# Cross attention in a four-block transformer kernel: value products of one unit in every step instead of two units in every second step

## The chip, the cores and the metric

The kernel runs on one core of a Trainium2 chip. The metric is the device time of one execution in microseconds. The engines are named as in the profile: PE is TensorE (PEld its weight loads), DVE is VectorE, ACT is ScalarE, POOL is GpSimd, SP is SyncE, which only issues transfers here.

## The reference

Four blocks work one after the other on x (32 images of 100 tokens with 128 channels). Blocks 0, 1 and 3 contain a cross attention against a context of 1444 tokens per image, with 16 heads of 8 channels. Cut to what matters:

```python
def mha(q, k, v):                       # q (B, 100, 128), k and v (B, 1444, 128), H = 16
    scores = jnp.einsum('bqhd,bkhd->bhqk', qh, kh) / jnp.sqrt(d)
    attn = jax.nn.softmax(scores, axis=-1)
    out = jnp.einsum('bhqk,bkhd->bqhd', attn, vh)
    return out.reshape(B, Nq, C)

kv = context @ kv_w + kv_b              # blocks 1 and 3: of the normalised context
k, v = jnp.split(kv, 2, axis=-1)
x = x + mha(q, k, v) @ cross_o_w + cross_o_b
```

Around it stand self attention, projections, an MLP, and in block 2 an attention with a mixture of experts.

## The kernel before, in words

build() runs the stages one after the other; cross_attend (L753) is run three times, as cross0, cross1 and cross3. Cross1 and cross3 are "normed": they also normalise the context themselves, with statistics on VectorE (L1200, L1207, L1210), the scaling on GpSimd (normalise, L954), and transpositions on TensorE (turn, L1048). All engines run the same loop over periods, one per image b, of NU = 24 steps u each, and only semaphores tie them together. One period works on several images at once: scores and values of image b, maxima of image b + 1, value projection of b + 2, key projection and transposition of b + 3.

A unit is one of 24 parts of an image's attention: one of 12 chunks of 128 context tokens, for one half of the heads. Its work:

- **maxima** (L1029): eight bf16 matmuls into one of two buffers; VectorE reduces them (L1226) to block maxima. The maxima of step u wait for the reduction of step u - 2 (max_done).
- **scores** (L1073): the same products again with the shift included, into two banks of a ring of three; the ring also takes the projections and transpositions (bank_empty, L1004). So scores wait for the exponentials that read these banks before.
- **exponentials** (L1167) on ScalarE, two of 128x400 per unit (L1173), into one of PROBS = 4 buffers; they wait for the values of four units before (pv_done).
- **values** (L1088): four fp32 matmuls (L1095, each recorded as two), added up in PSUM bank SUM over the 24 units of an image. Unit 0 starts the sum anew, and so waits until VectorE has read the sums of the image before (sums_read, L1090). It reads them in finish_part (L515; L520, L521 and the count at L523), which VectorE does in steps 10 to 14 (FINISH_AT), the reading part in step 10, after that step's reduction (L1238 to L1244).

The unit of the scores in step u is us = (u - LATE) mod 24 with LATE = 8: step 8 has an image's unit 0, step 7 its unit 23. At the start of a period VectorE reduces the block maxima to chunk maxima (L1218), TensorE turns them in step 1 (L1046), and VectorE makes the shift out of them (L1232 to L1236), which SyncE brings into the queries. In steps 11, 12, 13 TensorE projects values (L1065, L1070), in 21, 22, 23 keys (L1056, L1062), in 18, 19, 20 of the normed stages it transposes the context (L1053).

The order on TensorE is written out by hand (L1100 to L1120): in each step what turns and projections are due, then maxima, then scores; in every odd step the values of two units follow.

```python
us = (u - LATE) % NU
if us == 1 and prev:
    values(b - 1, (r + 2) % 3, NU - 2)
    values(b - 1, (r + 2) % 3, NU - 1)
elif us % 2 == 1 and us >= 3 and exists("S", u, b):
    bb, rv = (b, r) if u >= LATE else (b - 1, (r + 2) % 3)
    values(bb, rv, us - 3)
    values(bb, rv, us - 2)
```

Of the kernel before, what the change touches and what calls it, by code (L numbers as in the profile page):

```python
# [79 lines left out]
def build(nc, x, ctx_t, ctx_n, cond_t, weights, cols, rows, const, out, NB, last=99, probe=None):  # L80
    NG = NB // GB
    with ExitStack() as top:
# [424 lines left out]
        def at(count):  # L507

            return OPEN + (max(count, 0) if isinstance(count, int) else count)
# [243 lines left out]
        def cross_attend(name, kv, bk, bv, nth, normed=False, eps=1e-6, modulated=False):  # L753
# [12 lines left out]
            NU = NHALF * CHUNKS  # L766
# [47 lines left out]
            with Stage(name) as st:  # L814
# [43 lines left out]
                def exists(kind, u, b):  # L858

                    if not isinstance(b, int):  # L860
                        return True
                    if kind == "S":
                        return 0 <= (b if u >= LATE else b - 1) < NB
                    return 0 <= b < NB if kind == "turn" else -2 <= b < NB - 2 if kind == "V" else -3 <= b < NB - 3
# [24 lines left out]
                with st.block() as block:  # L889
# [111 lines left out]
                    def _(pe):  # L1001
# [23 lines left out]
                        def period(b, r, prev, now, nxt, prep, soon, load):  # L1025
# [3 lines left out]
                            def maxima(u):  # L1029
                                if u == 0:  # L1030
                                    pe.wait_ge(packed_in, at((n + 1) * NPACK))
                                pe.wait_ge(max_done, at(n * NU + u - 1))
                                k0 = u // 2 * P
                                base = u % 2 * 1024 + 112
                                for i in range(8):
                                    pr, a = 4 * (u % 2) + i // 2, i % 2
                                    rows = slice(a * SLOT, (a + 1) * SLOT)
                                    o = base + a * GT + i // 2 * TOK
                                    mm = pe.matmul(flat[:, o:o + TOK], kx[rn][rows, pr, k0:k0 + P], qx[rn][rows, pr, :],  # L1039
                                                   start=True, stop=True, tile_position=(a * SLOT, 0))  # L1040
                                mm.then_inc(max_ps, 1)

                            def turn_maxima(u):
                                bank_empty("turn", u, 0, b)
                                pe.wait_ge(cmax_ready, at(b + 1))
                                pe.transpose(ps[:, bank_of("turn", u, 0, r), 0:P], cmax[:, :], ident).then_inc(shift_ps, 1)  # L1046

                            def turn(u, t):  # L1048
                                bank_empty("T", u, t, b)
                                pe.wait_ge(xn_ready, at(t3 * 3 + t + 1))  # L1050
                                bank = bank_of("T", u, t, r)
                                for c in range(4):
                                    tr = pe.transpose(ps[:, bank, c * P:(c + 1) * P], xn[:, 4 * t + c, :], ident)  # L1053
                                tr.then_inc(xnT_ps, 1)

                            def project_k(u, t):  # L1056
                                bank_empty("K", u, t, b)
                                if normed:
                                    pe.wait_ge(xt_ready, at(t3 * 3 + t + 1))
                                elif t == 0:  # L1060
                                    pe.wait_ge(ctx_in, loads_before + (t3 + 1) * NCTX)
                                pe.matmul(ps[:, bank_of("K", u, t, r), :], W[:, 0:P], xt[:, t * TBLK:(t + 1) * TBLK],  # L1062
                                          start=True, stop=True).then_inc(k_ps, 1)

                            def project_v(u, t):  # L1065
                                bank_empty("V", u, t, b)
                                bank = bank_of("V", u, t, r)
                                for c in range(4):
                                    k0 = (4 * t + c) * P
                                    mm = pe.matmul(ps[:, bank, c * P:(c + 1) * P], xt[:, k0:k0 + P], W[:, P:2 * P], start=True, stop=True)  # L1070
                                mm.then_inc(v_ps, 1)

                            def scores(u):  # L1073
                                us, rs = (u - LATE, r) if u >= LATE else (u - LATE + NU, (r + 2) % 3)
                                if us == 0:
                                    pe.wait_ge(shift_in, at((b + 1) * NSHIN))
                                bank_empty("S", u, 0, b)
                                bank_empty("S", u, 1, b)
                                k0 = us // 2 * P
                                for i in range(8):  # L1080
                                    pr, a = 4 * (us % 2) + i // 2, i % 2
                                    rows = slice(a * SLOT, (a + 1) * SLOT)
                                    mm = pe.matmul(ps[:, bank_of("S", u, a, r), i // 2 * TOK:(i // 2 + 1) * TOK],  # L1083
                                                   kx[rs][rows, pr, k0:k0 + P], qx[rs][rows, pr, :],
                                                   start=True, stop=True, tile_position=(a * SLOT, 0))
                                mm.then_inc(score_ps, 1)

                            def values(bb, rv, k):  # L1088
                                c, half_ = k // 2, k % 2
                                if k == 0:  # L1090
                                    pe.wait_ge(sums_read, at(bb))
                                pe.wait_ge(prob_ready, at(2 * (bb * NU + k + 1)))
                                for j in range(COLT):
                                    c0 = c * VC + VP * (COLT * half_ + j)
                                    mm = pe.matmul(ps[32 * j:32 * j + 32, SUM, half_ * 2 * TOK:(half_ + 1) * 2 * TOK],  # L1095
                                                   v[rv][:, c0:c0 + 32], prob[:, k % PROBS, :, j * TOK:(j + 1) * TOK],
                                                   start=(k == 0), stop=(k == NU - 1), tile_position=(0, 32 * j))
                                mm.then_inc(pv_done, 1)

                            for u in range(NU):  # L1100
                                if now and u == TURN_AT:
                                    turn_maxima(u)
                                if soon and u in T_AT:
                                    turn(u, T_AT.index(u))
                                if soon and u in K_AT:
                                    project_k(u, K_AT.index(u))
                                if prep and u in V_AT:
                                    project_v(u, V_AT.index(u))
                                if nxt:
                                    maxima(u)  # L1110
                                if exists("S", u, b):
                                    scores(u)
                                us = (u - LATE) % NU
                                if us == 1 and prev:
                                    values(b - 1, (r + 2) % 3, NU - 2)
                                    values(b - 1, (r + 2) % 3, NU - 1)
                                elif us % 2 == 1 and us >= 3 and exists("S", u, b):
                                    bb, rv = (b, r) if u >= LATE else (b - 1, (r + 2) % 3)
                                    values(bb, rv, us - 3)
                                    values(bb, rv, us - 2)  # L1120

                        run(Body(pe, period))

                    @block.scalar
# [677 lines left out]
```

## Time and profile before

| | us |
|---|---|
| median of 3 runs | 6646.0 (6638.23 to 6648.06) |
| the profiled execution | 6628.52 |
| its span | 6626.7 |
| TensorE matmuls busy (65296) | 4553.9 (69%) |
| VectorE busy | 3889.8 (59%) |
| ScalarE busy | 3072.4 (46%) |
| GpSimd busy | 1932.3 (29%) |
| mean granted TensorE clock over the span | 0.807 |

The three cross attentions lie, each with its start and end, in 615 to 1810, 2620 to 3945 and 5190 to 6545 us of the span. Busy shares of the whole span mix stages with different limits; what the change touches must be read inside these stretches, and there by the waits and by the order of time. A granted clock of 1.0 is 2.4 GHz and 0.5 is 1.2 GHz. Times in the timeline count from the span's start; a row's second number is its length, and for several instructions (x8, x16) the length of all of them.

### The profile page before, as it was taken

Reading aid. Unit: us, or ns where it says so; the run is one execution under the profiler, and the core shown is the slowest. Engines: PE = TensorE matmul, PEld = TensorE weight load, DVE = VectorE, ACT = ScalarE, POOL = GpSimd, SP = SyncE. Lnnn points to the kernel's source line nnn. Section 1 sums busy time; section 2 is a strip of 40 time slices with the busy share of each in tenths; the row PEclk is TensorE's granted clock in tenths of the full one; section 3 lists DMA queues with packets and bytes.
Section 4 is the critical chain, followed back from the end, with each engine's and each line's share of the span. In section 5 each row is a group of like instructions: output and inputs, shape, how many; then the busy total and the mean of one; then the engine's idle time right before and its main releaser. Section 6 shows DMA issues by size and latency. Waiting matters only on the chain. (4 is left out here: it accounts for less than half of the span.)

```text
span 6626.7 us, 179348 instructions
## 1 busy us (share of the span) xinstructions
PE 4553.9 (69%) x65296; PEld 2841.1 (43%) x65296; DVE 3889.8 (59%) x7508; ACT 3072.4 (46%) x6506; POOL 1932.3 (29%) x2295
## 2 busy tenths in 40 slices
PE   3554887878754463778878875466677487777786
PEld 2332544545522231445545542255454254444453
DVE  2554777777722463777877862322223477777784
ACT  1211666666722120466666662233212266666674
POOL 1103323233200202555554510000000554544550
PEclk6555999999966555899999986677777599999998
DMA  1201433434200211333334410133200233333331
GB/s 26 39 17 46 102 84 83 103 83 95 66 4 1 39 25 25 87 83 83 83 84 90 91 38 4 32 98 98 72 0 0 67 86 78 86 79 82 84 83 28
DMA packets 417698, 406.61 MB, mean 61 GB/s; under 512 B 164532, under 2 KB 334388, under 8 KB 416664
## 3 DMA queue, kind: packets, MB, share of 16 engines
q1 hardware_dynamic: 416920, 395.97, 26.9%
q8 instruction: 521, 8.54, 0.6%
q14 instruction: 257, 2.11, 0.1%
HBM read 131.28 MB, written 2.25 MB: 20 GB/s over the span
## 5 line engine op out<-in xcount | busy, mean ns | idle before, releaser
L1226 DVE TRANSPOSE_TENSOR_REDUCE cross_block_max<-cross_psum 128x25 f32<-128x800 f32 x2304 | 2276.0, 1003 | 889.4 <-PE cross_psum L1039 841.4
L1173 ACT ACTIVATE cross_prob<-cross_psum 128x400 f32<-128x400 f32 x4608 | 2065.5, 501 | 848.9 <-PE cross_psum L1083 805.9
L1095 PE MATMUL cross_psum<-cross_prob,cross_v_and_ones 128*32 128x200 f32 x18432 | 1087.0, 355 | 87.7 <-ACT cross_prob L1173 38.3
L1039 PE MATMUL cross_psum<-cross_q_packed,cross_k_packed 64*128 64x100 bf16 x18432 | 855.8, 213 | 274.7 <-DVE cross_block_max L1226 145.0
L1083 PE MATMUL cross_psum<-cross_q_packed,cross_k_packed 64*128 64x100 bf16 x18432 | 836.0, 210 | 260.7 <-ACT cross_prob L1173 201.8
L1039 PEld LDWEIGHTS cross_psum<-cross_q_packed,cross_k_packed 64*128 64x128 bf16 x18432 | 508.5, 97 | 893.0 <-DVE cross_block_max L1226 442.3
L1083 PEld LDWEIGHTS cross_psum<-cross_q_packed,cross_k_packed 64*128 64x128 bf16 x18432 | 542.5, 97 | 398.5 <-ACT cross_prob L1173 335.7
L1095 PEld LDWEIGHTS cross_psum<-cross_prob,cross_v_and_ones 128*32 128x32 f32 x18432 | 501.7, 113 | 305.8 <-ACT cross_prob L1173 52.1
L985 POOL CAST cross_k_part<-cross_k_rest 128x512 bf16<-128x512 f32 x288 | 176.8, 614 | 1417.6 <-ACT cross_k_rest L1148 1417.6
L1062 PE MATMUL cross_psum<-cross_ctx_channels,cross_w 128*128 128x512 f32 x576 | 351.3, 694 | 115.8 <-DMA cross_ctx_channels<-in_ctx_t 49.3
L1070 PE MATMUL cross_psum<-cross_w,cross_ctx_channels 128*128 128x128 f32 x2304 | 352.0, 298 | 32.4 <-ACT cross_v_and_ones L1152 26.4
L990 POOL TENSOR_TENSOR cross_k_part<-cross_k_rest,cross_k_part 128x512 bf16<-128x512 f32 x288 | 333.8, 1159 | 51.5 <-POOL cross_k_part L990 34.3
L987 POOL TENSOR_TENSOR cross_k_rest<-cross_k_rest,cross_k_part 128x512 f32<-128x512 f32 x288 | 333.6, 1158 | 52.2 <-POOL cross_k_part L988 34.8
L1070 PEld LDWEIGHTS cross_psum<-cross_w,cross_ctx_channels 128*128 128x128 f32 x2304 | 295.8, 200 | 89.5 <-ACT cross_v_and_ones L1152 42.7
L715 ACT ACTIVATE self_prob<-self_psum 100x800 f32<-100x800 f32 x128 | 105.4, 836 | 458.0 <-PE self_psum L686 458.0
L1148 ACT ACTIVATE cross_k_rest<-cross_psum,bias_columns 128x512 f32<-128x512 f32 x288 | 198.0, 688 | 255.5 <-PE cross_psum L1062 255.3
L1152 ACT ACTIVATE cross_v_and_ones<-cross_psum 128x512 f32<-128x512 f32 (+1 forms) x288 | 163.9, 569 | 290.3 <-PE cross_psum L1070 290.3
L1370 PE MATMUL attend_psum<-attend_prob_turned,attend_ctx_tokens 121*128 121x100 f32 (+1 forms) x768 | 169.4, 417 | 156.5 <-DMA attend_ctx_tokens<-in_ctx_n 156.5
L245 POOL MEMSET pre_ln_minus_half<- 100x4 f32 x4 | 0.4, 101 | 902.2 <-POOLq L130 902.2
L957 POOL TENSOR_TENSOR cross_rstd<-cross_var_eps,cross_minus_half 128x12 f32<-128x12 f32 x64 | 145.2, 2268 | 381.7 <-DVE cross_var_eps L1210 381.4
L1053 PE MATMUL cross_psum<-constants,cross_ctx_tokens 128*128 128x128 f32 x768 | 138.1, 307 | 152.0 <-POOL cross_ctx_tokens L969 117.3
L666 PE MATMUL self_psum<-self_k_packed,self_q_packed 128*100 128x100 bf16 x1024 | 118.4, 292 | 166.1 <-DVE self_minus_max L725 84.2
(208 smaller groups left out, 5650.4 us busy)
## 6 DMA issues: line engine op xcount, KB each, us to landing
cross_k_packed<-cross_k_part SPq DMA_DIRECT2D x576, 384.0 KB
cross_ctx_tokens<-in_ctx_n SPq DMA_DIRECT2D x64, 704.0 KB, 4.6
attend_ctx_channels<-in_ctx_t SPq DMA_DIRECT2D x32, 722.0 KB
cross_ctx_channels<-in_ctx_t SPq DMA_DIRECT2D x32, 704.0 KB, 6.0
attend_ctx_tokens<-in_ctx_n SPq DMA_DIRECT2D x32, 665.5 KB
cross_q_packed<-cross_q_part SPq DMA_DIRECT2D x576, 25.0 KB
self_q_packed<-self_q_part SPq DMA_DIRECT2D x192, 50.0 KB
self_k_packed<-self_k_part SPq DMA_DIRECT2D x192, 50.0 KB
```

The lines of the kernel that those rows point to most:

```text
L985: klink(pool.tensor_copy(kp[0][:, k], krest[:, k]))
L987: klink(pool.tensor_tensor(krest[:, k], krest[:, k], kp[0][:, k], ALU.subtract))
L990: klink(pool.tensor_tensor(kp[2][:, k], krest[:, k], kp[1][:, k], ALU.subtract))
L1039: mm = pe.matmul(flat[:, o:o + TOK], kx[rn][rows, pr, k0:k0 + P], qx[rn][rows, pr, :], start=True, stop=True, tile_position=(a * SLOT, 0))
L1062: pe.matmul(ps[:, bank_of("K", u, t, r), :], W[:, 0:P], xt[:, t * TBLK:(t + 1) * TBLK], start=True, stop=True).then_inc(k_ps, 1)
L1070: mm = pe.matmul(ps[:, bank, c * P:(c + 1) * P], xt[:, k0:k0 + P], W[:, P:2 * P], start=True, stop=True)
L1083: mm = pe.matmul(ps[:, bank_of("S", u, a, r), i // 2 * TOK:(i // 2 + 1) * TOK], kx[rs][rows, pr, k0:k0 + P], qx[rs][rows, pr, :], start=Tr ...
L1095: mm = pe.matmul(ps[32 * j:32 * j + 32, SUM, half_ * 2 * TOK:(half_ + 1) * 2 * TOK], v[rv][:, c0:c0 + 32], prob[:, k % PROBS, :, j * TOK:( ...
L1148: act.activation(krest[:, t * TBLK:(t + 1) * TBLK], ps[:, bank_of("K", u, t, r), :], ACT.Identity, bias=col(bk)).then_inc(k_ready, 1)
L1173: act.activation(prob[:, k % PROBS, a, :], ps[:, bank_of("S", u, a, r), 0:GT], ACT.Exp, scale=ISQ).then_inc(prob_ready, 1)
L1226: dve.tensor_reduce(bmax[:, u, :], flat[:, base:base + 2 * GT].rearrange("p (k i) -> p k i", i=32), AX.X, ALU.max, apply_transpose=True).t ...
L1370: mm = pe.matmul(ps[:, 6, 0:TOK], xn[0:rows_of[c], c, :], probT[0:rows_of[c], c, :], start=(c == 0), stop=(c == CHUNKS - 1))
```

## The change

TensorE does the values of one unit in each step: those of unit us - 2 after the scores of unit us, and in the first two steps of an image (us 0 and 1) units 22 and 23 of the image before. Unit 0 comes in step 10 instead of step 11. No instruction is added or removed.

```diff
                                 us = (u - LATE) % NU
-                                if us == 1 and prev:
-                                    values(b - 1, (r + 2) % 3, NU - 2)
-                                    values(b - 1, (r + 2) % 3, NU - 1)
-                                elif us % 2 == 1 and us >= 3 and exists("S", u, b):
+                                if us < 2 and prev:
+                                    values(b - 1, (r + 2) % 3, NU - 2 + us)
+                                elif us >= 2 and exists("S", u, b):
                                     bb, rv = (b, r) if u >= LATE else (b - 1, (r + 2) % 3)
-                                    values(bb, rv, us - 3)
                                     values(bb, rv, us - 2)
```

## Rows read from the trace of the kernel before

**Rows 1.** Windows, two cross attentions: PE, PEld, DVE, ACT, POOL busy, PEclk, DMA, GB/s.

```profile
...
700.00:1800.00 1100.00, 887.49 (x17989) 558.85 (x17981) 835.71 (x1039) 735.66 (x1626) 337.34 (x455) 0.96 0.40 90
2720.00:3920.00 1200.00, 962.90 (x18754) 607.96 (x18752) 955.40 (x1760) 796.98 (x1751) 596.93 (x696) 0.97 0.38 83
```

**Rows 2.** Waits: who <- what ended the wait, us, times, longest.

```profile
...
PE cross_psum L1083 <- ACT cross_prob L1173: 201.8, 448, 1.1
...
PE cross_psum L1039 <- issue: 121.9, 56, 4.5
```

**Rows 3.** Timeline, first cross attention, steps 6 and 7 of an image: start us, length us.

```profile
...
1004.29 0.35 PE L1039 MATMUL cross_psum<-cross_q_packed,cross_k_packed 64*128 64x100 bf16 x8
...
1004.48 0.34 PE L1083 MATMUL cross_psum<-cross_q_packed,cross_k_packed 64*128 64x100 bf16 x8
...
1004.66 0.34 PE L1039 MATMUL cross_psum<-cross_q_packed,cross_k_packed 64*128 64x100 bf16 x8
1004.69 1.91 DVE L1226 TRANSPOSE_TENSOR_REDUCE cross_block_max<-cross_psum 128x25 f32<-128x800 f32 x2 [0.32 <-PE cross_psum L1039]
1004.87 1.85 ACT L1173 ACTIVATE cross_prob<-cross_psum 128x400 f32<-128x400 f32 x4 [0.38 <-PE cross_psum L1083]
...
1005.43 0.35 PE L1083 MATMUL cross_psum<-cross_q_packed,cross_k_packed 64*128 64x100 bf16 x8 [0.42 <-ACT cross_prob L1173]
...
1005.71 0.88 PE L1095 MATMUL cross_psum<-cross_prob,cross_v_and_ones 128*32 128x200 f32 x16
...
1006.53 0.35 PE L1039 MATMUL cross_psum<-cross_q_packed,cross_k_packed 64*128 64x100 bf16 x8
```

**Rows 4.** Timeline of the same pair, window ended ahead of the second unit's values.

```profile
...
1005.71 0.55 PE L1095 MATMUL cross_psum<-cross_prob,cross_v_and_ones 128*32 128x200 f32 x8
```

**Rows 5.** Timeline, first cross attention, steps 10 and 11 of an image.

```profile
...
1008.76 0.35 PE L1039 MATMUL cross_psum<-cross_q_packed,cross_k_packed 64*128 64x100 bf16 x8
...
1008.96 0.34 PE L1083 MATMUL cross_psum<-cross_q_packed,cross_k_packed 64*128 64x100 bf16 x8
...
1009.23 1.16 PE L1070 MATMUL cross_psum<-cross_w,cross_ctx_channels 128*128 128x128 f32 x8
...
1010.52 0.43 DVE L521 SCALAR_TENSOR_TENSOR cross_own_head<-cross_psum,constants,cross_own_head 128x200 f32<-128x200 f32 x1
...
1011.13 0.89 PE L1095 MATMUL cross_psum<-cross_prob,cross_v_and_ones 128*32 128x200 f32 x16 [0.28 <-DVEq L523]
```

**Rows 6.** Timeline, second cross attention (normed), the same steps.

```profile
...
3072.52 0.98 DVE L1226 TRANSPOSE_TENSOR_REDUCE cross_block_max<-cross_psum 128x25 f32<-128x800 f32 x1
...
3072.61 0.34 PE L1083 MATMUL cross_psum<-cross_q_packed,cross_k_packed 64*128 64x100 bf16 x8
...
3073.68 0.98 DVE L1226 TRANSPOSE_TENSOR_REDUCE cross_block_max<-cross_psum 128x25 f32<-128x800 f32 x1
...
3075.62 0.89 PE L1095 MATMUL cross_psum<-cross_prob,cross_v_and_ones 128*32 128x200 f32 x16 [1.11 <-ACT cross_prob L1173]
```

**Rows 7.** Timeline, second cross attention, TensorE, steps 18 to 23.

```profile
...
3090.70 0.35 PE L1039 MATMUL cross_psum<-cross_q_packed,cross_k_packed 64*128 64x100 bf16 x8
...
3093.48 0.66 PE L1053 MATMUL cross_psum<-constants,cross_ctx_tokens 128*128 128x128 f32 x4
...
3101.49 0.35 PE L1039 MATMUL cross_psum<-cross_q_packed,cross_k_packed 64*128 64x100 bf16 x8
```

**Rows 8.** Timeline and windows around a stop, first cross attention, steps 15 to 17.

```profile
...
1019.31 0.35 PE L1039 MATMUL cross_psum<-cross_q_packed,cross_k_packed 64*128 64x100 bf16 x4 [2.12 <-issue]
...
1021.47 0.52 PE L1039 MATMUL cross_psum<-cross_q_packed,cross_k_packed 64*128 64x100 bf16 x8
...
1024.85 0.27 PE L1039 MATMUL cross_psum<-cross_q_packed,cross_k_packed 64*128 64x100 bf16 x2
...
1015.10:1018.50 3.40, 1.87 (x52) 1.13 (x45) 3.15 (x5) 2.33 (x6) 0.00 (x0) 1.00 1.07 219
...
1021.90:1025.30 3.40, 3.13 (x54) 1.87 (x52) 1.92 (x2) 1.80 (x4) 0.00 (x0) 0.50 0.07 13
```

## The prediction

> **What bounds the kernel now.** The page has the span, 6626.7 us (in the table above); that execution took 6628.5 us, 17.5 below the median of the runs, 6646.0. The windows over the inner part of two of the three cross attentions come next [rows 1]: VectorE is busy 76 and 80% of it, TensorE 81 and 80%, ScalarE 67 and 66%; the granted clock is 0.96 and 0.97. No engine is full, so waits decide. Among the waits [rows 2] TensorE's scores (L1083) wait 201.8 us for exponentials, 448 times, and its maxima (L1039) stop 121.9 us for "issue", that is, for nothing the profile shows.
>
> The timeline of an undisturbed pair of steps shows how the first of these arises [rows 3]. TensorE does maxima, scores, maxima, scores, values of two units, and the next maxima: 1004.29 to 1006.53, 2.24 us for two steps. ScalarE needs 1.85 of them for its four exponentials, VectorE 1.91 for its two reductions. The cycle that closes is scores, two values, maxima, scores, the first exponential, scores; TensorE idles 0.42 before the scores at 1005.43. The scores' ring has three banks, so scores wait for the first exponential of the unit before, and that one could not start earlier because its scores stood behind two values.
>
> **The change, part by part.** The instructions stay the same in kind and number. Only their order in TensorE's queue changes; no DMA is moved and SyncE's and GpSimd's queues are as before.
>
> *Pairs.* The values of two units last 0.88 [rows 3], those of the first alone 0.55 [rows 4], so a second unit adds 0.33 to 0.36; from their start to the next maxima two take 0.82, so one takes 0.46. A new step on TensorE is maxima to scores 0.19, scores to values 0.28 (1005.43 to 1005.71), values to maxima 0.46: 0.93. The other cycles are as long: from scores to the exponential 0.39 (1004.48 to 1004.87), an exponential of about 0.50, 0.06 until the next scores: 0.95; and a reduction, half of 1.91: 0.95. So a step is 0.95 and a pair 1.90 where it was 2.24, a gain of 0.34. In the first cross attention steps 4 to 9 gain 3 x 0.34 less 0.10 where they begin, 0.92; steps 16 to 19 two pairs, 0.7; steps 20 to 23, where TensorE also projects keys, an estimated 0.2. Steps 0 to 3 gain nothing: there VectorE's chain of chunk maximum, two reductions and shift is late next. The sum is 1.8 per image. In the two normed cross attentions VectorE also does the statistics, and its reductions at 3072.52 and 3073.68 have only aggregations and no idle between them, 1.16 apart [rows 6]: VectorE is late next, and steps 2 to 10 gain nothing. Six of the steps 17 to 23 take 10.79 now, from 3090.70 to 3101.49 [rows 7]. A transposition adds 0.59 to a step (3093.48 to the maxima behind it), a key projection 1.05, near the 1.08 of a value projection (1.16 less what the next matmuls overlap) [rows 5]; so they become 2 x 1.52 + 3 x 1.98 + 0.93 = 9.91, and step 17 gives 0.4. That is 1.3, of which 0.36, won in step 23, is given back to VectorE's chain in steps 0 to 2: 0.95.
>
> *The first unit of an image.* Its values must not start before VectorE has read the sums of the image before (sums_read), which it does in step 10 after that step's reduction. The change moves these values from step 11 to step 10, with the wait, ahead of the value projection, maxima and scores of step 11. In [rows 5] step 10 has its maxima at 1008.76 and scores at 1008.96; VectorE has read the sums at 1010.52 + 0.43 = 1010.95, and the values start at 1011.13, 2.37 after the maxima. Meanwhile TensorE does a projection, maxima and scores, and idles only 0.28. After the change nothing covers the wait: it stands from about 1009.24 to 1011.13, 1.9 us. The next projection but one, now at 1011.13 + 0.82, 3.19 after the maxima, comes at 2.37 + 0.46 + 1.08 + 0.19 + 0.28 + 0.46 = 4.84: a loss of 1.65. In a normed stage the scores of step 10 are at 3072.61 and the values at 3075.62 [rows 6]: the stand is 3.01 - 0.28 = 2.7 us, and the loss the same 1.65, since the projection, maxima and scores that now stand ahead of the values come behind them. Those queued behind are the scores and maxima of step 11, for which ScalarE and VectorE wait.
>
> Per image the first cross attention gains 1.8 - 1.65, 0.15; each normed one loses 1.65 - 0.95 = 0.7. Times 32 and 64 images: -5 + 45 = +40 us.
>
> *The clock.* The maxima that resume at 1019.31 had stopped for 2.12 us [rows 8]; behind them the granted clock is 0.50, the 1.2 GHz level where it had been at 2.4, and a pair takes 3.38 (1021.47 to 1024.85) instead of 2.24, a loss of 0.34 per us. After the idle of 1.11 at 3075.62 the values still last 0.89 [rows 6], so that one cost no clock. The new stand of 1.9 or 2.7 us comes once per image. I take it to lower the clock two times in three at 1.9 us and nine in ten at 2.7, being nearer to 2.12 than to 1.11. One pair at the low level costs 1.1, six us of it 2.0; I take 1.5. 32 x 0.66 x 1.5 + 64 x 0.9 x 1.5 = 118 us. Bounds: none (the stand never lowers it) and 96 x 2.0 = 192.
>
> *The issue stops.* Those of [rows 2], like the 2.12 us of [rows 8], come once in most images, at steps 11 to 18, behind the new stand. Just before, the DMA engines are full (1.07) [rows 8]. If a transfer that TensorE needs ends at a time of its own, an engine that arrives 1.65 us later waits less. The most is the whole 121.9 us, the least nothing, or 96 x 0.3 = 30 us more if the stops merely move into worse places; I take -50, not half of the most, since the chain that starts those transfers comes 0.36 later too.
>
> Sum: +40 + 118 - 50 = +108 us: 6736 against the profiled execution's 6628.5, 6754 against the median.
>
> *A rule against the change.* TensorE goes from the 64*128 tiles of the scores to the 128*32 tiles of the values and back 24 times an image instead of 12. By [rows 3] that part of a pair costs 0.18 (scores to maxima) + 0.28 + 0.82 = 1.28 now and 2 x (0.28 + 0.46) = 1.48 after, 0.2 more, which the step of 0.95 still covers. The Trainium skill (TensorEngine Tiling (Array Packing), section Key Properties) says that a change of the tiling mode, not of the tile alone, drains the engine; by that rule, with nothing covering the drains, the sum is that of rival C.
>
> **Rivals.**
> A, faster. The stand replaces the issue stop instead of adding to it: the stops and their low clock vanish. Then +40, minus 120 of stops, the clock's losses merely moved: 6646 - 80 = 6566, or up to 6640 if half of that comes. For it: the stops lie behind the stand. Against: the transfers they seem to wait for are shifted as well, and the low clock would come without them. It decides where the stand costs less than 1 us or the stops fall under 50 us in sum.
> B, much slower. Low clock holds on through steps 14 to 17, where TensorE waits for VectorE anyway and does not fill itself; 2.5 us lost per image and no stop saved: 40 + 96 x 2.5 = +280, 6926; with 1.5 us per image 6830.
> C, TensorE bound. Were nothing of the switches covered and no wait removed, 12 x 0.2 x 96 = +230 us, 6876. The rows speak against it, 0.93 being under 0.95, but the margin is small.
> D, no change: gains, stand and stops cancel, 6646. The order is hand-written and the wait is explicit, so that the change does nothing at all is excluded.
>
> **How the numbers follow.** Forecast (6690 to 6810) 0.50; A 0.20; B 0.15; C 0.05; D 0.10. About 0.2%, 13 us, is what a measurement here can tell from no change. Faster 0.18, same 0.10, slower 0.72. The range takes in part of A and of B: 6600 to 6880.
>
> **What the changed profile would show.** Right: values in every step, pairs at 1.9 us in the first cross attention; before the first values of an image an idle of 1.9 or 2.7 us, ended by sums_read; the granted clock of those windows down to about 0.90; L1083's wait for exponentials well under 201.8; the issue stops shorter. The forecast is wrong if the clock stays at 0.96 (then about 6640), or if the pairs stay above 2.1.

## The result, and the profile after

The changed kernel takes 6720.15 us (median of 4 runs, 6708.98 to 6730.53) against 6645.36 (4 runs, 6638.23 to 6648.06): slower, 1.0114 times, 95% interval 1.0096 to 1.0132. The forecast was 6754 with a range of 6600 to 6880. The profiled execution took 6718.07 us, its span is 6716.3.

The windows over the inner part of the first two cross attentions, which answer to [rows 1] (PE, PEld, DVE, ACT and POOL busy, granted clock, DMA share, GB/s):

```profile
...
700.00:1800.00 1100.00, 943.96 (x17783) 535.46 (x17777) 825.08 (x1028) 729.79 (x1608) 337.54 (x455) 0.95 0.40 90
2720.00:3920.00 1200.00, 997.79 (x17742) 572.73 (x17740) 919.47 (x1699) 759.77 (x1664) 594.27 (x688) 0.94 0.37 80
```

TensorE is busy for longer with slightly fewer instructions per stretch, and the clock is down from 0.96 and 0.97 to 0.95 and 0.94. In the third (5290 to 6500 us) it fell from 0.96 to 0.92. The waits of TensorE, which answer to [rows 2]:

```profile
...
PE cross_psum L1095 <- DVEq L523: 210.3, 93, 2.7
...
PE cross_psum L1039 <- issue: 53.7, 21, 4.0
...
PE cross_psum L1070 <- issue: 42.3, 20, 3.8
PE cross_psum L1083 <- ACT cross_prob L1171: 37.5, 120, 0.7
...
PE cross_psum L1083 <- issue: 20.0, 22, 2.7
...
PE cross_psum L1095 <- issue: 7.8, 5, 2.9
```

Three things are to be seen. The scores' wait for exponentials is nearly gone, 37.5 us from 201.8. In its place the values wait 210.3 us, 93 times, for VectorE's count at L523 (sums_read), where it was 24.7. The issue stops (TensorE idle while the profile shows nothing that it waits for) are shorter, 53.7 + 42.3 + 20.0 + 7.8 = 124 us; the same sum before, with the smaller lines that [rows 2] leaves out, is 121.9 + 31.8 + 24.6 + 5.8 = 184.

The order of time in undisturbed steps of the first cross attention (TensorE alone), which answers to [rows 3]:

```profile
...
1001.42 0.35 PE L1039 MATMUL cross_psum<-cross_q_packed,cross_k_packed 64*128 64x100 bf16 x8
1001.62 0.35 PE L1083 MATMUL cross_psum<-cross_q_packed,cross_k_packed 64*128 64x100 bf16 x8
1001.90 0.55 PE L1095 MATMUL cross_psum<-cross_prob,cross_v_and_ones 128*32 128x200 f32 x8
1002.38 0.35 PE L1039 MATMUL cross_psum<-cross_q_packed,cross_k_packed 64*128 64x100 bf16 x8
...
1003.34 0.35 PE L1039 MATMUL cross_psum<-cross_q_packed,cross_k_packed 64*128 64x100 bf16 x8
```

Maxima start at 1001.42, 1002.38 and 1003.34: a step is 0.96, a pair 1.92 instead of 2.24. Values to the next maxima are 0.48, scores to values 0.28, as the forecast had taken out of rows that showed only pairs.

Step 10 of an image in the first and in the second cross attention, which answer to [rows 5] and [rows 6]:

```profile
...
1004.29 0.35 PE L1039 MATMUL cross_psum<-cross_q_packed,cross_k_packed 64*128 64x100 bf16 x8
...
1004.49 0.35 PE L1083 MATMUL cross_psum<-cross_q_packed,cross_k_packed 64*128 64x100 bf16 x8
...
1006.05 0.43 DVE L521 SCALAR_TENSOR_TENSOR cross_own_head<-cross_psum,constants,cross_own_head 128x200 f32<-128x200 f32 x1
...
1006.66 0.68 PE L1095 MATMUL cross_psum<-cross_prob,cross_v_and_ones 128*32 128x200 f32 x8 [1.83 <-DVEq L523]
```

```profile
...
3090.28 0.35 PE L1039 MATMUL cross_psum<-cross_q_packed,cross_k_packed 64*128 64x100 bf16 x8 [0.25 <-DVE cross_block_max L1224]
...
3090.48 0.36 PE L1083 MATMUL cross_psum<-cross_q_packed,cross_k_packed 64*128 64x100 bf16 x8
...
3092.88 0.43 DVE L521 SCALAR_TENSOR_TENSOR cross_own_head<-cross_psum,constants,cross_own_head 128x200 f32<-128x200 f32 x1
...
3093.50 0.55 PE L1095 MATMUL cross_psum<-cross_prob,cross_v_and_ones 128*32 128x200 f32 x8 [2.66 <-DVEq L523]
...
3093.97 1.63 PE L1070 MATMUL cross_psum<-cross_w,cross_ctx_channels 128*128 128x128 f32 x8
...
3095.54 0.52 PE L1039 MATMUL cross_psum<-cross_q_packed,cross_k_packed 64*128 64x100 bf16 x8
...
3096.32 0.90 PE L1095 MATMUL cross_psum<-cross_prob,cross_v_and_ones 128*32 128x200 f32 x8
```

The stand ahead of unit 0's values is 1.83 and 2.66 us. The values start 2.37 us after the maxima in the first case, to the hundredth what it was before the change; only the work that covered the wait is gone. In the second, the projection behind it lasts 1.63 instead of 1.16 us and unit 1's values 0.90 instead of 0.55. The windows around it say why (same columns as above):

```profile
...
3087.40:3090.80 3.40, 2.79 (x68) 1.54 (x64) 3.40 (x12) 2.33 (x6) 1.87 (x5) 1.00 0.72 172
3090.80:3094.20 3.40, 0.74 (x12) 0.39 (x11) 2.85 (x12) 0.90 (x2) 0.00 (x0) 1.00 1.03 199
3094.20:3097.60 3.40, 3.40 (x34) 2.40 (x34) 1.35 (x4) 1.50 (x3) 0.00 (x0) 0.54 1.06 215
3097.60:3101.00 3.40, 3.40 (x56) 2.75 (x55) 2.16 (x3) 1.67 (x4) 2.82 (x3) 0.96 0.95 163
```

During the stand TensorE does 0.74 us of work; in the next stretch, where it is busy throughout, the granted clock is 0.54, nearly all of it at 1.2 GHz, and behind that it is back at 2.4.

One gain was in no forecast. When VectorE has done the maxima of the last image, scores, exponentials and values still go on. The first and last starts of the maxima and of the values, in the source view of the kernel before and of the one after:

```profile
...
L1039 PE MATMUL cross_psum<-cross_q_packed,cross_k_packed x18432: 201/206/283, 624.7 to 6526.9; 64*128 64x100 bf16 x199
```

```profile
...
L1095 PE MATMUL cross_psum<-cross_prob,cross_v_and_ones x18432: 329/333/543, 672.4 to 6577.1; 128*32 128x200 f32 x199
```

```profile
...
L1039 PE MATMUL cross_psum<-cross_q_packed,cross_k_packed x18432: 201/206/283, 625.8 to 6627.0; 64*128 64x100 bf16 x199
```

```profile
...
L1095 PE MATMUL cross_psum<-cross_prob,cross_v_and_ones x18432: 329/357/544, 670.8 to 6666.8; 128*32 128x200 f32 x199
```

From the last maxima to the last values of the third cross attention are 50.2 us before and 39.8 after. The same end is 10.3 and 9.9 us shorter in the other two, 31 us in all. From the first to the last maxima the three stages are 9.5, 58.6 and 51.6 us longer. The sum, 119.7 - 31 = 89, is the difference of the spans (89.6): next to nothing moved outside the cross attentions.

### The profile page after: what moved, and what is told of

Read it like the earlier page. It is cut to its first block and busy times, and to the rows that moved or that the text cites. A ratio compares the mean times of both kernels' runs of the same rounds, so it can differ in the third digit from the quotient of the medians.

```text
span 6716.3 us, 179348 instructions
## 1 busy us (share of the span) xinstructions
PE 4787.3 (71%) x65296; PEld 2797.0 (42%) x65296; DVE 3913.1 (58%) x7508; ACT 3075.8 (46%) x6506; POOL 1934.6 (29%) x2295
## 3 DMA queue, kind: packets, MB, share of 16 engines
HBM read 131.28 MB, written 2.25 MB: 20 GB/s over the span
## 5 line engine op out<-in xcount | busy, mean ns | idle before, releaser
L1095 PE MATMUL cross_psum<-cross_prob,cross_v_and_ones 128*32 128x200 f32 x18432 | 1324.2, 360 | 219.4 <-DVEq L523 210.3
L1039 PEld LDWEIGHTS cross_psum<-cross_q_packed,cross_k_packed 64*128 64x128 bf16 x18432 | 496.9, 98 | 1024.1 <-DVE cross_block_max L1224 670.6
L1083 PEld LDWEIGHTS cross_psum<-cross_q_packed,cross_k_packed 64*128 64x128 bf16 x18432 | 539.8, 97 | 219.2 <-ACT cross_prob L1171 136.5
L1095 PEld LDWEIGHTS cross_psum<-cross_prob,cross_v_and_ones 128*32 128x32 f32 x18432 | 374.6, 110 | 432.1 <-issue 148.2
L1070 PE MATMUL cross_psum<-cross_w,cross_ctx_channels 128*128 128x128 f32 x2304 | 425.7, 340 | 48.4 <-issue 42.3
L1070 PEld LDWEIGHTS cross_psum<-cross_w,cross_ctx_channels 128*128 128x128 f32 x2304 | 360.5, 238 | 168.9 <-issue 122.0
L990 POOL TENSOR_TENSOR cross_k_part<-cross_k_rest,cross_k_part 128x512 bf16<-128x512 f32 x288 | 333.4, 1158 | 51.6 <-POOL cross_k_part L990 34.3
L1368 PEld LDWEIGHTS attend_psum<-attend_prob_turned,attend_ctx_tokens 121*128 121x128 f32 (+1 forms) x768 | 162.2, 324 | 161.8 <-issue 155.8
```

The source lines that it names most:

```text
L990: klink(pool.tensor_tensor(kp[2][:, k], krest[:, k], kp[1][:, k], ALU.subtract))
L1368: mm = pe.matmul(ps[:, 6, 0:TOK], xn[0:rows_of[c], c, :], probT[0:rows_of[c], c, :], start=(c == 0), stop=(c == CHUNKS - 1))
```

## The experiments

All times are medians, with the kernel before at 6639 to 6643 us on the same chips; "stops" is TensorE's idle put down to "issue" on the lines of the cross attention.

### unit0_alone: the stand without the finer steps

```diff
+elif us == 2 and exists("S", u, b):
+    values(b, r, 0)
 elif us % 2 == 1 and us >= 3 and exists("S", u, b):
     bb, rv = (b, r) if u >= LATE else (b - 1, (r + 2) % 3)
-    values(bb, rv, us - 3)
+    if us > 3:
+        values(bb, rv, us - 3)
     values(bb, rv, us - 2)
```

> The kernel before with one thing of the change: unit 0's values stand in step 10, all others stay in pairs in the odd steps (unit 1 alone in step 11). Theory: the stand alone costs 96 x 1.65 = 158 us and its low clock 65 us, little of it won back: about 6850 us, ratio 1.03. Rival (the stand costs only through the clock): 6710 us. Rival (it is hidden by the issue stops behind it): under 6690 us.

Measured: 6820.08 us (4 runs), ratio 1.0266 (1.0246 to 1.0287). One set of four matmuls per image, one step earlier, costs 177 us, where about 207 had been expected. The stands are those of the changed kernel, the scores' wait is still there, and the stops are down from 184 to 85 us:

```profile
...
PE cross_psum L1095 <- DVEq L523: 212.1, 93, 2.7
...
PE cross_psum L1083 <- ACT cross_prob L1176: 185.9, 412, 1.1
...
PE cross_psum L1039 <- issue: 75.9, 39, 4.5
```

So a stand takes the place of a part of the stops behind it (99 us of 184), but most of its price is not hidden there: the time rose by 177 us all the same.

### unit0_later and lag3: the finer steps without the stand

```diff
-elif us >= 2 and exists("S", u, b):
+elif us >= 3 and exists("S", u, b):
     bb, rv = (b, r) if u >= LATE else (b - 1, (r + 2) % 3)
+    if us == 3:
+        values(bb, rv, 0)
     values(bb, rv, us - 2)
```

> The changed order, but unit 0's values wait until step 11 and stand there with unit 1's, as before the change; every other unit keeps its own step. Theory (the changed kernel gains in the pairs and in the last image of each stage, and loses by the stand before unit 0's values and the low clock behind it): the stand of 1.75 to 2.5 us falls back to 0.3 to 1.1, the clock of the windows back to 0.96, and the gains stay: 32 x 1.8 + 64 x 0.95 + 3 x 10 = 149 us, so about 6500 us, ratio 0.977. Rival (the loss is the doubled change of tiles between 64*128 and 128*32): the time stays near the changed kernel's, 6700 us. Rival (the stand only replaced other stops): above 6600 us.

Measured: 6539.22 us (5 runs), ratio 0.9845 (0.9832 to 0.9859).

lag3 moves every unit one step back instead:

```diff
-if us < 2 and prev:
-    values(b - 1, (r + 2) % 3, NU - 2 + us)
-elif us >= 2 and exists("S", u, b):
+if us < 3 and prev:
+    values(b - 1, (r + 2) % 3, NU - 3 + us)
+elif us >= 3 and exists("S", u, b):
     bb, rv = (b, r) if u >= LATE else (b - 1, (r + 2) % 3)
-    values(bb, rv, us - 2)
+    values(bb, rv, us - 3)
```

> One unit's values in every step, three units behind the scores instead of two, so that unit 0 comes alone in step 11 and unit 23 in step 10. Theory: as unit0_later and a little better or the same, since step 11 has one unit instead of two: 6490 to 6510 us. Rival: the exponentials, which need the values of four units before, now wait for them in every step (a wait of ScalarE on L1095), and the sums of an image are read later: 6550 us or more.

Measured: 6532.85 us (5 runs), ratio 0.9826 (0.9813 to 0.984). They gain 104 and 111 us, where 149 and 133 to 153 had been expected. The finer steps do gain, and the doubled changes of tile are no loss. Most of what is missing came back as stops: 212 us in unit0_later and 220 in lag3, for 184 in the kernel before. lag3's fear, that exponentials wait for values in every step, did not come true: its step is 0.95 to 0.96 too.

### filled and filled_long: TensorE kept at work through the stand

```diff
     bb, rv = (b, r) if u >= LATE else (b - 1, (r + 2) % 3)
+    if us == 2 and prev and prep:
+        bank_empty("V", u + 1, 0, b)
+        for i in range(9 if normed else 6):
+            pe.matmul(ps[:, bank_of("V", u + 1, 0, r), 0:100], W[:, 0:P], W[:, 0:100], start=True, stop=True)
     values(bb, rv, us - 2)
```

> The changed kernel, with 6 (normed 9) additional fp32 matmuls of the weights with themselves, 128*128 by 100 columns, into the free bank of the ring between the scores of step 10 and unit 0's values; their results are overwritten and count for nothing. They keep TensorE at work through most of the stand. Theory: the low clock behind the stand costs about 65 us (the windows' clock fell from 0.96, 0.97, 0.96 to 0.95, 0.94, 0.92, 190 us more at 1.2 GHz, 0.34 lost of each): with the clock back at 0.96 or above the kernel takes about 6655 us. Rival (the low clock falls where VectorE is late anyway and costs nothing): 6720 us as the changed kernel. If the added matmuls delay unit 0's values: above 6720.

Measured: 6570.65 us (4 runs), ratio 0.989 (0.9875 to 0.9905): 150 us less than the changed kernel with 696 matmuls more, and 73 us less than the kernel before. Expected were 6655 us: the low clock had been priced at 65 us, less than half of what filling the stand gave back. The same step of the second cross attention:

```profile
...
3033.54 0.35 PE L1039 MATMUL cross_psum<-cross_q_packed,cross_k_packed 64*128 64x100 bf16 x8
...
3034.03 2.25 PE L1121 MATMUL cross_psum<-cross_w 128*128 128x100 f32 x18
3036.76 0.55 PE L1095 MATMUL cross_psum<-cross_prob,cross_v_and_ones 128*32 128x200 f32 x8 [0.47 <-DVEq L523]
3037.23 1.16 PE L1070 MATMUL cross_psum<-cross_w,cross_ctx_channels 128*128 128x128 f32 x8
3038.32 0.36 PE L1039 MATMUL cross_psum<-cross_q_packed,cross_k_packed 64*128 64x100 bf16 x8
```

The values start 3.22 us after the maxima, as in the changed kernel (3093.50 - 3090.28), and the median over all images is the same in both kernels, 2.37 in the first cross attention and 3.22 in the others. So unit 0 starts no earlier. But the projection behind it takes 1.16 instead of 1.63. The added matmuls fill 2.25 us and 0.47 of idle stay. The clock of the three windows is 0.97, 0.98 and 0.97.

filled_long does it with fewer and longer instructions:

```diff
-        for i in range(9 if normed else 6):
-            pe.matmul(ps[:, bank_of("V", u + 1, 0, r), 0:100], W[:, 0:P], W[:, 0:100], start=True, stop=True)
+        for i in range(4 if normed else 3):
+            pe.matmul(ps[:, bank_of("V", u + 1, 0, r), 0:2 * P], W[:, 0:P], W[:, :], start=True, stop=True)
```

> filled with 3 (normed 4) matmuls of 256 columns instead of 6 (9) of 100, so about as much work in fewer instructions. Theory (it is the clock): 6560 to 6590 us as filled. Rival (more instructions ahead of the stand change when the next ones are fetched, and so the stops): clearly nearer to 6720 us than to 6571.

Measured: 6608.25 us (4 runs), ratio 0.9945 (0.9927 to 0.9964), nearer to filled than to the changed kernel, but outside the 6560 to 6590 expected. Its stops are 147 us where filled has 112. The two times are 38 us apart, and two things can make that up: these 35 us, and the clock, whose three windows show 0.95, 0.98 and 0.96, some 70 us more at 1.2 GHz than in filled. Counted in full they come to more than 38, so this pair does not tell them apart, and up to 38 of filled's 150 us may come from the stops and not from the clock. Why the shorter instructions have fewer stops stays open.

### alone_filled: do the two prices add up

The matmuls of filled ahead of values(b, r, 0) in unit0_alone.

> unit0_alone with the 6 (normed 9) additional matmuls of filled in its stand. Theory (the stand costs twice, by the shift and by the low clock behind it, and the two add up): the filling gives back what it gave to the changed kernel, about 150 us, so 6820 - 150 = 6670 us, and what is left over the kernel before, some 25 us, is the shift less the issue stops that it shortens. Rival (the 150 us came from something else in the new order, as the finer steps): a gain under 75 us, above 6745 us.

Measured: 6682.91 us (4 runs), ratio 1.0056 (1.0035 to 1.0076): 137 us back where filled got 150. The filling gives nearly the same with and without the finer steps, so the two prices add up.

### early_sums and later_early: the wait itself made shorter

```diff
 for u in range(NU):
+    if prev and u == FINISH_AT[0]:
+        dve.wait_ge(pv_done, at(b * NU))
+        flink = Chain(dve, fin, b - 1, NFIN)
+        finish_part(dve, flink, sums_read, ps[:, SUM, :], sel, den, b - 1, bv, 0)
     if nxt:
...
     if prev and u in FINISH_AT:
         part = FINISH_AT.index(u)
-        if part == 0:
-            dve.wait_ge(pv_done, at(b * NU))
-            flink = Chain(dve, fin, b - 1, NFIN)
-        finish_part(dve, flink, sums_read, ps[:, SUM, :], sel, den, b - 1, bv, part)
+        if part > 0:
+            finish_part(dve, flink, sums_read, ps[:, SUM, :], sel, den, b - 1, bv, part)
```

> The changed order, and VectorE reads the sums of the image before ahead of step 10's reduction instead of behind it. Theory: unit 0's values start about 0.9 us earlier after the maxima of step 10, the stand falls from 1.75 and 2.5 us to about 0.9 and 1.5; 96 x 0.95 = 91 us of shift, half of the low clock's 100 us, less some 25 us of issue stops that come back: about 6600 us. Rival (VectorE sets the end of steps 10 to 14 and only changes the order of its work): 6700 us or more.

Measured: 6632.44 us (10 runs), ratio 0.9976 (0.9964 to 0.9989): 88 us less than the changed kernel, 120 expected, and now no slower than the kernel before. Step 10 of the first cross attention:

```profile
...
1007.24 0.35 PE L1039 MATMUL cross_psum<-cross_q_packed,cross_k_packed 64*128 64x100 bf16 x8
...
1008.04 0.43 DVE L521 SCALAR_TENSOR_TENSOR cross_own_head<-cross_psum,constants,cross_own_head 128x200 f32<-128x200 f32 x1
...
1008.66 0.81 PE L1095 MATMUL cross_psum<-cross_prob,cross_v_and_ones 128*32 128x200 f32 x8 [0.87 <-DVEq L523]
1008.71 1.02 DVE L1228 TRANSPOSE_TENSOR_REDUCE cross_block_max<-cross_psum 128x25 f32<-128x800 f32 x1 [0.24 <-DVE cross_own_head L521]
```

The values start 1.42 after the maxima instead of 2.37; over all images the stand falls from 210.3 to 126.0 us. The clock recovers only in part (0.94, 0.95, 0.94), and the stops rise to 157 us.

later_early is unit0_later with the same edit on VectorE:

> unit0_later with the early reading of early_sums. Theory: little stands there now (1.1 us in a normed image before the values of step 11), so at most 64 x 0.7 = 45 us: 6495 to 6539 us. Rival (the reduction of step 10, which now comes 0.85 us later, holds TensorE's maxima of step 12): no gain or a loss, 6540 to 6570 us.

Measured: 6508.98 us (5 runs), ratio 0.9793 (0.9775 to 0.9811), inside the 6495 to 6539 expected and the fastest kernel of the study that does all the work: 2.1% under the kernel before, 3.1% under the changed one.

### half_keys: what the issue stops wait for

```diff
-sp.dma_start(kx[rp][term_rows(j), :, :], kp[K_PART[j]][:, :]).then_inc(packed_in, 16)
+sp.dma_start(kx[rp][term_rows(j), :, 0:KW // 2], kp[K_PART[j]][:, 0:KW // 2]).then_inc(packed_in, 16)
```

> later_early, but each of the six transfers that bring the key parts into the packed keys takes only the first half of the columns; the second half keeps what was there, so scores of these context tokens are not those of the reference. Nothing else changes, no engine has less to compute. It measures the assumption of the prediction that the issue stops wait for something behind these transfers. Theory: the stops (in later_early 223 us on four TensorE lines, at steps 11 to 18, when the DMA engines are full) fall to a fraction, under 80 us, and with their low clock 200 us or so go: about 6330 us. Rival (they are stops of TensorE's own queue, at places of the program that the transfers have nothing to do with): they stay above 180 us and the time at 6509.

Measured: 6367.76 us (4 runs), ratio 0.9591 (0.9571 to 0.961), 141 us less than later_early (the kernel leaves out half of the columns of the packed keys, and computes something else). TensorE's stops, in later_early and then in half_keys:

```profile
...
PE cross_psum L1039 <- issue: 106.0, 51, 3.9
...
PE cross_psum L1083 <- issue: 57.2, 37, 4.3
...
PE cross_psum L1070 <- issue: 50.3, 31, 2.7
...
PE cross_psum L1095 <- issue: 9.9, 9, 1.9
```

```profile
...
PE cross_psum L1039 <- issue: 39.5, 15, 4.3
...
PE cross_psum L1083 <- issue: 8.1, 16, 1.2
...
PE cross_psum L1095 <- issue: 0.3, 1, 0.3
```

From 223 to 48 us: most of the stops do depend on these transfers. Most fall in the middle of a group of matmuls, where there is no semaphore. What they wait for stands in the trace of the kernel before: the page lists, beside the queue of the data, queues that bring instructions (packets, MB, share of 16 engines).

```profile
...
q8 instruction: 521, 8.54, 0.6%
q14 instruction: 257, 2.11, 0.1%
```

The packets of q8 are 16 KB each and are TensorE's: filled, in which TensorE alone has more instructions, has 529 of them, and q14 stays at 257. Of the 919 stops in the traces of all eleven kernels 916 end between 1.1 and 2.0 us after such a packet has landed; of moments taken at random in the first cross attention 13% do. By this the stops are TensorE waiting for its next instructions; it is read from the order of time and was not tried by itself. They are of two kinds. In later_early 103 stops, 178.0 us, come when the DMA engines have been busy for more than half of the 1.5 us before (87 of them in the middle of a group); in half_keys there is none of these. The other 25, 45.3 us, are still there, as 32 with 47.8 us. The long ones among these come once in six images, 2.9 to 4.3 us in half_keys, ahead of the maxima of step 0, where the hardware loop over six periods (L871) begins anew. What on the way of a packet is late behind the other transfers is not shown.

The Trainium skill (Runtime: NRT & Kernel Launch, Instruction fetch mechanics) says that the sequencer fetches its instructions through a DMA queue of its own, and that the cost of this is mostly hidden. The trace agrees on the queue; the 178 us of stops are not hidden. The gain was smaller than the 180 us expected.

## Why the prediction held, point by point

**The pair.** 0.95 per step and 1.90 per pair forecast, 0.96 and 1.92 measured, from rows that had no single values in them. In these steps (0.20 + 0.28 + 0.48) TensorE has no idle left, so it is now level with ScalarE's cycle and VectorE. Rival C in its price, 12 x 0.2 us per image with no wait removed, is out: unit0_later and lag3 are faster than the kernel before. But the margin is gone; that a dearer step on TensorE would show in the time is argued, not tried. The Trainium skill (TensorEngine Tiling (Array Packing), Key Properties) says that a change of the tiling mode drains the engine. The rows agree so far that each change takes 0.10 us more than staying; the type changes there too, from bf16 to fp32, so how much of it is the drain is not shown. The waits that the finer steps removed were larger.

**The gain of the finer steps.** Forecast 32 x 1.8 + 64 x 0.95 = 118 us. unit0_later gains 104 with 28 us more stops. The time at 1.2 GHz in a window is 2 x (1 - clock) x length. Windows over the inner part of its three stages, each ended at the stage's last maxima (same columns as above):

```profile
...
700.00:1780.00 1080.00, 940.81 (x17827) 531.49 (x17821) 832.40 (x1032) 729.74 (x1611) 336.13 (x453) 0.95 0.41 91
2720.00:3870.00 1150.00, 987.43 (x18355) 565.49 (x18357) 948.90 (x1740) 778.56 (x1712) 584.53 (x682) 0.97 0.40 85
5290.00:6440.00 1150.00, 967.58 (x17800) 550.36 (x17794) 918.33 (x1687) 769.20 (x1659) 564.32 (x659) 0.96 0.39 82
```

They make 108 + 69 + 92 = 269 us, and those of the kernel before (0.96, 0.97, 0.96) 88 + 72 + 97 = 257, so 12 us more. With 0.5 us lost of each (below) the steps themselves gain about 138. The term missed the 31 us at the ends of the stages, where no image's maxima are left and neither VectorE nor the chunk maximum sets the pace. The count of "32 images" took the last one for one like the others; this is the step of the sum that failed: with 149 in place of 118 the forecast's sum would have been +77, and +75 was measured.

**The stand.** Forecast 1.9 and 2.7 us of idle and 1.65 us of shift per image, 158 us. Measured idle 1.83 and 2.66. alone_filled, with the clock mostly given back, is 43 us over the kernel before, with 98 us of stops for 184 and, its windows being at 0.98, 0.98 and 0.97, 92 us less at 1.2 GHz: 43 + 86 + 46 = 175.

**The clock.** Forecast 118 us, with 1.5 us lost per lowered image. From the windows the changed kernel has 110 + 144 + 194 = 448 us at 1.2 GHz for 257 before. filled has 187, is 150 us faster and has 11 fewer us of stops: 139 / 261 = 0.53 lost per us; filled_long, with 255 us and 23 more of stops, 112 + 23 over 193, gives 0.70. So the 191 us more cost 100 to 135, as far as all of the filling's gain beyond the stops is the clock's. The profile was forecast to show about 0.90; it shows 0.95, 0.94 and 0.92. That the total was met is luck, two errors that cancel: the rate of 0.34, read from a pair that also waits for ScalarE, was too low for the projections, which wait for nobody, and the low time was less, 191 us and not the 118 / 0.34 = 347 implied. The Trainium skill (Perfetto Trace Analysis, Matmul Optimizations) says that matmuls should run back-to-back in batches, since the engine scales its power with its use; filled agrees, with its 150 us.

**The stops.** Forecast -50, measured 184 to 124, -60. The forecast took 121.9 us, one line of four, for the most that could go, and left 62 us of stops on the other lines out. The assumption that the stops wait for a transfer that ends at a time of its own held; by the trace it is that of the next instructions. So did taking only a part. Of the stops behind full DMA engines 140 us shrank to 76; the others, 44 us, partly of the loop, stayed, at 48.

**The sum.** -138 + 175 + 100 to 135 - 60 = +77 to +112, measured +75. The parts are read from different kernels and overlap, and the clock's is the most that it can be, so I take each as good to some 20 us. Rival A, the stand replacing the stops, did not come: they fell by 60 us, not 120, and the low clock was added, not moved. Rival B did not either, with +75 for its +184 to +280: in the windows shown the clock is back at 0.96 in the stretch that holds step 12, before the steps where TensorE waits for VectorE.

## What to carry to other kernels

Finer interleaving pays where an engine in a cycle with another is blocked by a double portion, but look at the one element of the sequence that has a wait the others do not have: here a twenty-fourth of the moved work decided the sign. Ask of each moved instruction what it waited for and what covered that wait; 1.65 us per image was readable in the rows of before. And look at the last iteration of a software pipeline by itself, because its bound is another one.

## What the runs showed of the hardware

- A stand of TensorE of 1.8 to 2.7 us once in 37 to 42 us cost, besides itself, up to 100 to 135 us in 6700 through the clock. 150 us came back by useless matmuls in the stand, with unit 0's values starting no earlier.
- TensorE stops for up to 4.3 us, mostly in the middle of a group, while the DMA engines are full with packed keys for a later image, and goes on 1.1 to 2.0 us after a 16 KB packet of its own instruction queue has landed. Halving these transfers took away all 178 us of such stops; the others, 45 to 48 us, stayed, among them one of 2.9 to 4.3 us each time that the loop over six images begins anew. The stops shrink when a wait stands ahead of them (184 to 85 and 124 us) and grow when it is removed (212 to 223), so a saved wait is worth less than its length.
- A change from the 64*128 bf16 tiles of the scores to the 128*32 fp32 tiles of the values costs 0.10 us (scores to values 0.28, scores to maxima 0.18), and the way back about as much (values to maxima 0.46 to 0.48, values to further values 0.36). Tile and type change together here.
